# One-hot counting MLP: the head reordered, one chunk of weights unsplit instead of two, counting bursts moved within each tile

### What does this kernel compute?

```python
def _L0_rec_ref(x, W1, b1, W2, b2):
    B, M, N, D, C = (1024, 100, 5000, 256, 625)
    b, n = (x.shape[0], W1.shape[1])
    bipr = jnp.zeros((b, n + 1), jnp.float32)
    bipr = bipr.at[jnp.arange(b)[:, None], x].set(1.0)
    bipr = bipr[:, :-1]
    h = bipr @ W1.T + b1
    return h @ W2.T + b2
```

### What does the change do?

Head: tile 0's digits are made in SBUF, their high digits are widened by ScalarE instead of VectorE, and all of tile 0's one-hot rows come before tile 1's digits, which VectorE now cuts and widens itself. The ids arrive in two pieces instead of three. Fewer matmuls warm TensorE up. ScalarE splits chunks 1 and 2 earlier. Chunk 8 is split too, and only chunk 9 used whole. Tile 1's four bursts go between chunks of tile 0's first layer. From tile 1 on, one-hot rows are made in three blocks (64, 32, 32 rows) instead of two, the counting bursts come later among the 40 steps, and the places of transposes, second layer and halves shift with them.

```diff
 COUNT_STEPS = len(STEPS)
 BURSTS = COUNT_STEPS // COUNT_SLOTS
 FIRST_BLOCKS = [(0, 32), (32, 64), (64, 96), (96, 128)]
-BLOCKS = [(0, 64), (64, 128)]
+BLOCKS = [(0, 64), (64, 96), (96, 128)]
 CHUNKS = 10
 CHUNK_HI = HI // CHUNKS
-WHOLE_CHUNKS = [8, 9]
-FIRST_HI_BEFORE = [14, 22, 30, 36]
-HI_BEFORE = [11, 19, 28, 35]
-WARM_UP = 20
+WHOLE_CHUNKS = [9]
+FIRST_HI_BEFORE = [26, 29, 34, 39]
+HI_BEFORE = [24, 31, 35, 38]
+WARM_UP = 14
 KEEP_WARM = 8
-assert len(HI_BEFORE) == BURSTS and TILES % 2 == 0
+assert len(HI_BEFORE) == len(FIRST_HI_BEFORE) == BURSTS and TILES % 2 == 0
 assert CHUNK_HI * CHUNKS == HI and 11 * HI <= BANK
...
         wrap_psum = digit_bank[0:IDS, TILE:2 * TILE]
         id_psum = digit_bank[0:IDS, 2 * TILE:3 * TILE].bitcast(i32)
+        low_psum = digit_bank[0:IDS, 3 * TILE:4 * TILE].bitcast(i32)
         acc = ctx.enter_context(nc.psum_tensor("acc", [TILE, 2 * BANK], f32))
         fin = ctx.enter_context(nc.psum_tensor("fin", [P, 2 * BANK], f32))
         fin_last = counts[:, 0:2].rearrange("p x n -> p (x n)")
...
         hT_psum = [acc[:, half * BANK:half * BANK + D].rearrange("p (c b) -> p c b", c=D_HALVES)
                    for half in range(2)]
-        ids_landed = [sem(f"ids_landed{n}") for n in range(3)]
+        ids_landed = [sem(f"ids_landed{n}") for n in range(2)]
         small_landed = sem("small_landed")
         w_landed = [sem(f"w_landed{c}") for c in range(CHUNKS)]
         const_made = sem("const_made")
         vec_chain = sem("vec_chain")
         digit_in_psum = sem("digit_in_psum")
         digits_int = sem("digits_int")
-        first_digits_ready = sem("first_digits_ready")
+        lows_first = sem("lows_first")
+        highs_first = sem("highs_first")
         digits_ready = sem("digits_ready")
         w_high_ready = sem("w_high_ready")
         w_low_ready = sem("w_low_ready")
...
         y_ready = sem("y_ready")
         y_stored = [sem(f"y_stored{half}") for half in range(2)]
-        pieces = [(0, TILE), (TILE, 2 * TILE), (2 * TILE, BATCH)]
+        pieces = [(0, TILE), (TILE, BATCH)]
         def rows_of(t):
             return slice(t * TILE, (t + 1) * TILE)
...
         def chunk(c):
             return slice(c * CHUNK_HI, (c + 1) * CHUNK_HI)
-        def widen(copy, t):
-            for ints, to in ((lows_i, lows), (ids_i, highs)):
-                last = copy(to[:, rows_of(t), :], ints[:, rows_of(t)].unsqueeze(2).broadcast_to([IDS, TILE, 2]))
-            return last
+        def widen(copy, to, ints, t):
+            return copy(to[:, rows_of(t), :], ints.unsqueeze(2).broadcast_to([IDS, TILE, 2]))
         block = ctx.enter_context(nc.Block())
         @block.sync
         def _(sp):
             for c in range(CHUNKS):
-                if c < 2:
-                    lo, hi = pieces[c]
-                    sp.dma_start(ids_i[:, lo:hi], ids[:, lo:hi]).then_inc(ids_landed[c], 16)
-                if c == 4:
-                    lo, hi = pieces[2]
-                    sp.dma_start(ids_i[:, lo:hi], ids[:, lo:hi]).then_inc(ids_landed[2], 16)
+                if c in (0, 4):
+                    lo, hi = pieces[c // 4]
+                    sp.dma_start(ids_i[:, lo:hi], ids[:, lo:hi]).then_inc(ids_landed[c // 4], 16)
                 sp.dma_start(w1_s[:, chunk(c), :], w1[:, chunk(c), :]).then_inc(w_landed[c], 16)
             sp.dma_start(w2_s[:, :, :], w2).then_inc(small_landed, 16)
             sp.dma_start(b1_s[:, :], b1).then_inc(small_landed, 16)
...
                     .then_inc(w_low_ready, 1)
-            pool.wait_ge(first_digits_ready, 1)
+            pool.wait_ge(lows_first, 1)
             for c in range(CHUNKS):
                 split_low(c)
         @block.vector
         def _(dve):
-            def cut(t):
+            def cut(t, wrap, x_new, low, high):
                 x = ids_i[:, rows_of(t)]
                 if t > 0:
                     dve.wait_ge(digits_int, t)
-                nc.vector.tensor_scalar(wrap_psum, x, 0.0, float(N_IDS + 1), ALU.is_lt, ALU.mult)\
-                    .then_inc(vec_chain, 1)
-                dve.wait_ge(vec_chain, 2 * t + 1)
-                nc.vector.tensor_tensor(id_psum, x, wrap_psum, ALU.add).then_inc(vec_chain, 1)
-                dve.wait_ge(vec_chain, 2 * t + 2)
-                nc.vector.tensor_scalar(lows_i[:, rows_of(t)], id_psum, LO - 1, None, ALU.bitwise_and)
-                nc.vector.tensor_scalar(x, id_psum, LO_BITS, None, ALU.arith_shift_right).then_inc(digits_int, 1)
+                nc.vector.tensor_scalar(wrap, x, 0.0, float(N_IDS + 1), ALU.is_lt, ALU.mult).then_inc(vec_chain, 1)
+                dve.wait_ge(vec_chain, 3 * t + 1)
+                nc.vector.tensor_tensor(x_new, x, wrap, ALU.add).then_inc(vec_chain, 1)
+                dve.wait_ge(vec_chain, 3 * t + 2)
+                nc.vector.tensor_scalar(low, x_new, LO - 1, None, ALU.bitwise_and).then_inc(vec_chain, 1)
+                nc.vector.tensor_scalar(high, x_new, LO_BITS, None, ALU.arith_shift_right).then_inc(digits_int, 1)
+            def cut_past_gpsimd(t):
+                cut(t, wrap_psum, id_psum, lows_i[:, rows_of(t)], ids_i[:, rows_of(t)])
             def one_hot(t, n):
                 lo, hi = blocks_of(t)[n]
                 if t > 0:
-                    if n == 0:
-                        dve.wait_ge(digits_ready, t)
+                    if n == 0 and t > 1:
+                        dve.wait_ge(digits_ready, t - 1)
                     dve.wait_ge(counted, (t - 1) * COUNT_STEPS + hi // 32 * COUNT_SLOTS)
                 rows = slice(t * TILE + lo, t * TILE + hi)
                 for digits, at, width in ((lows, 0, LO), (highs, LO, HI)):
+                    if t == 0 and n == 0 and digits is highs:
+                        dve.wait_ge(highs_first, 1)
                     last = nc.vector.tensor_tensor(
                         hot[:, lo:hi, at:at + width].rearrange("m b (v w) -> m b v w", w=2),
                         digits[:, rows, :].unsqueeze(2).broadcast_to([IDS, hi - lo, width // 2, 2]),
...
             nc.vector.tensor_copy(digit_bank[:, 0:LO // 2].bitcast(i32), digit[:, :].bitcast(i32))\
                 .then_inc(digit_in_psum, 1)
             dve.wait_ge(ids_landed[0], 16)
-            cut(0)
+            first_low, first_high = lows_i[:, rows_of(0)], ids_i[:, rows_of(0)]
+            cut(0, first_low.bitcast(f32), first_high, first_low, first_high)
             dve.wait_ge(digit_in_psum, 1)
-            dve.wait_ge(digits_int, 1)
-            widen(nc.vector.tensor_copy, 0).then_inc(first_digits_ready, 1)
-            dve.wait_ge(first_digits_ready, 1)
-            one_hot(0, 0)
-            one_hot(0, 1)
+            dve.wait_ge(vec_chain, 3)
+            widen(nc.vector.tensor_copy, lows, first_low, 0).then_inc(lows_first, 1)
+            dve.wait_ge(lows_first, 1)
+            for n in range(len(FIRST_BLOCKS)):
+                one_hot(0, n)
             dve.wait_ge(ids_landed[1], 16)
-            cut(1)
-            one_hot(0, 2)
-            one_hot(0, 3)
-            one_hot(1, 0)
-            dve.wait_ge(ids_landed[2], 16)
-            cut(2)
-            one_hot(1, 1)
+            cut(1, wrap_psum, id_psum, low_psum, id_psum)
+            dve.wait_ge(vec_chain, 6)
+            widen(nc.vector.tensor_copy, lows, low_psum, 1).then_inc(lows_first, 1)
+            dve.wait_ge(digits_int, 2)
+            widen(nc.vector.tensor_copy, highs, id_psum, 1).then_inc(highs_first, 1)
+            dve.wait_ge(lows_first, 2)
+            dve.wait_ge(highs_first, 2)
+            for n in range(len(BLOCKS)):
+                one_hot(1, n)
+            cut_past_gpsimd(2)
             dve.wait_ge(small_landed, 3 * 16)
             for t in range(TILES - 1):
+                if t == 0:
+                    add_halves(t)
                 if t + 2 < TILES:
                     one_hot(t + 2, 0)
-                add_halves(t)
+                if t > 0:
+                    add_halves(t)
                 if t + 3 < TILES:
-                    cut(t + 3)
+                    cut_past_gpsimd(t + 3)
                 if t + 2 < TILES:
                     one_hot(t + 2, 1)
+                    one_hot(t + 2, 2)
                     finish(t)
             add_halves(TILES - 1)
             finish(TILES - 2)
...
         def _(act):
             def widen_tile(t):
                 act.wait_ge(digits_int, t + 1)
-                widen(lambda to, ints: nc.scalar.activation(to, ints, ACT.Copy), t).then_inc(digits_ready, 1)
+                copy = lambda to, ints: nc.scalar.activation(to, ints, ACT.Copy)
+                if t > 0:
+                    widen(copy, lows, lows_i[:, rows_of(t)], t)
+                widen(copy, highs, ids_i[:, rows_of(t)], t).then_inc(highs_first if t == 0 else digits_ready, 1)
             def split_high(c):
                 act.wait_ge(w_landed[c], 16)
...
                                                 bias=b1_s[:, c:c + 1])
                 last.then_inc(hT_ready, 1)
+            def burst_to_bits(t, burst):
```

(68 more changed lines are left out.)

### Where does the old version spend its time?

One profiled execution on the slowest core, in us unless ns is written; L12 is line 12 of the kernel. 1 busy time (PEld: TensorE's weight loads), 2 busy tenths in 40 slices (PEclk: granted clock), 3 DMA queues, 4 the chain that ended last, 5 costly groups with the idle time before them and its releaser, 6 DMA issues.

```text
span 143.5 us, 3428 instructions
## 1 busy us (share of the span) xinstructions
PE 136.8 (95%) x1520; PEld 110.0 (77%) x1520; DVE 110.4 (77%) x88; ACT 66.8 (47%) x145; POOL 24.4 (17%) x17
## 2 busy tenths in 40 slices
PE   5999979999999999999999999999999999999991
PEld 5998868887877787687867886878688877888840
DVE  2999999999996999698979897989989882010022
ACT  3249799908261726253543455344615360621110
POOL 2157789996000000000000000000000000000000
PEclk9999999999999999999999999999999999999999
DMA  3999992000001000020002000200020001000004
GB/s 74 324 329 322 346 366 92 0 0 5 0 5 61 28 7 0 18 78 0 0 5 89 0 5 0 89 5 0 0 94 0 0 5 60 29 5 0 0 15 164
DMA packets 7352, 9.39 MB, mean 65 GB/s; under 512 B 638, under 2 KB 5958, under 8 KB 7338
## 3 DMA queue, kind: packets, MB, share of 16 engines
q1 hardware_dynamic: 7338, 9.18, 19.5%
HBM read 6.61 MB, written 2.56 MB: 64 GB/s over the span
## 4 chain that ended last, share of the span: by engine, by line
PE 83%; DVE 7%; issue 4%; ACT 2%; DMA 1%; DVEq 0%
PE acc L355 46%; PE counts L338 16%; PE fin L387 11%; PE acc L371 5%; DVE hot L210 5%; PE acc L366 2%; ACT bits L286 2%; DMA ids_i<-ids 1%; PE counts L387 1%; PE acc L382 1%; DVE y L267 0%; DVE digit_bank L196 0%; DVE lows_i L198 0%; DVE digit_bank L193 0%; DVE ids_i L199 0%
## 5 line engine op out<-in xcount | busy, mean ns | idle before, releaser
L210 DVE TENSOR_TENSOR hot<-lows,digit_bank 100x8192 bf16<-100x8192 bf16 (+1 forms) x18 | 70.9, 3938 | 0.0
L355 PE MATMUL acc<-w_parts,bits 128*128 128x512 f32 x280 | 70.5, 399 | 0.0
L286 ACT ACTIVATE bits<-counts 128x440 fp32r<-128x440 f32 (+1 forms) x96 | 44.4, 545 | 40.1 <-PE counts L338 40.1
L355 PEld LDWEIGHTS acc<-w_parts,bits 128*128 128x128 f32 x280 | 50.2, 188 | 10.2 <-ACT bits L286 0.4
L338 PEld LDWEIGHTS counts<-hot 100*128 100x128 bf16 x1024 | 29.1, 96 | 6.8 <-issue 5.5
L338 PE MATMUL counts<-hot 100*128 100x40 bf16 x1024 | 31.7, 180 | 0.8 <-DVE hot L210 0.4
L177 POOL TENSOR_TENSOR w_parts<-w_place,w_parts 128x1024 fp32r<-128x1024 f32 x10 | 23.6, 2379 | 9.2 <-ACT w_parts L278 9.2
L210 DVE TENSOR_TENSOR hot<-highs,digit_bank 100x2560 bf16<-100x2560 bf16 (+1 forms) x18 | 24.0, 1333 | 0.0
L387 PE MATMUL fin<-w_s,hT 128*128 128x512 f32 (+1 forms) x56 | 16.9, 441 | 0.0
L222 DVE TENSOR_TENSOR h<-acc,h_high 128x256 f32<-128x256 f32 x8 | 3.4, 423 | 17.3 <-ACT h_high L295 17.3
L344 PE MATMUL fin<-ident 128*128 128x128 f32 x88 | 13.2, 317 | 1.7 <-POOL ident L170 1.7
(11 more groups left out here) (21 smaller groups left out, 25.9 us busy)
## 6 DMA issues: line engine op xcount, KB each, us to landing
w_place<-w SPq DMA_DIRECT2D x10, 512.0 KB, 9.2
out<-y SPq DMA_DIRECT2D x7, 312.5 KB, 2.3
w_s<-w SPq DMA_DIRECT2D x1, 625.0 KB, 8.2
b_s<-b SPq DMA_DIRECT2D x1, 312.5 KB, 8.0
ids_i<-ids SPq DMA_DIRECT2D x1, 300.0 KB
out<-y SPq DMA_DIRECT2D x1, 256.0 KB, 2.0
ids_i<-ids SPq DMA_DIRECT2D x2, 50.0 KB
out<-y SPq DMA_DIRECT2D x1, 56.5 KB, 1.9
```

What stands on the lines that cost most here:

```text
L210: last = nc.vector.tensor_tensor(hot[:, lo:hi, at:at + width].rearrange("m b (v w) -> m b v w", w=2), digits[:, rows, :].unsqueeze(2).broa ...
L286: nc.scalar.activation(bits[:, t % 2, :, lo:hi], counts[:, step % COUNT_SLOTS, 0:(hi - lo) * HI].rearrange("p (b k) -> p k b", k=HI), ACT. ...
L355: last = nc.tensor.matmul(acc[:, half * BANK:(half + 1) * BANK], bits[:, half, k, :], w_parts[:, k].rearrange("p x d -> p (x d)"), start=( ...
```

### How fast was the old version?

| what | before |
| --- | --- |
| time, median of three runs | 145.19 us (145.1 to 145.25) |
| profiled execution: its own time / its span | 145.28 us / 143.5 us |
| TensorE matmul busy | 136.8 us, 95% of the span |
| VectorE busy | 110.4 us, 77% |
| of it one-hot rows, low / high digits, all 8 tiles | 70.9 / 24.0 us |
| ScalarE busy | 66.8 us, 47% |
| chain that ended last, by engine | PE 83%, DVE 7%, issue 4%, ACT 2% |
| granted TensorE clock, mean | 0.999 of full speed |

### Did it help?

The edit cost 0.84% of the run time.

The changed kernel takes 146.38 us (median; 146.27 to 146.49) against 145.15 us of the kernel before: a ratio of 1.0084, 95% interval 1.0067 to 1.0102. It is slower by about 1.2 us, less than 1%, and the interval leaves out 1. The profiled execution took 146.37 us, with a span of 144.6 us against 143.5.

What follows compares the result with a forecast made beforehand. From about 19 us TensorE's in-order matmuls were taken to set the time, ahead of that VectorE's one-hot rows. 145.2 - 2.1 (head) + 3.7 (stalls) = 146.8 us, range 145.4 to 147.8.

Steps and rivals of the forecast that it cites:

- The head is shorter by about 2.9 us at the start of tile 1's first layer: Head, up to tile 1's first layer: shorter VectorE path, split chunk 8 and spread bursts start that layer about 2.9 us earlier.
- About 0.9 us of it is lost again as tile 2's one-hot rows wait for tile 0's halves: Start of tile 2: its one-hot rows wait for tile 0's halves, about 0.9 us lost, first layer about 2.0 us earlier.
- Two steps instead of five stall each of tiles 3 to 7 by 0.7 us: Behind the last burst: too few steps cover ScalarE's bits, so TensorE stalls about 0.7 us for each of tiles 3 to 7.
- 0.1 us more for four tiles, where ScalarE widens digits between closer bursts: Four of tiles 3 to 7: 0.1 us more stall each, where ScalarE widens digits between closer bursts.
- The sum: Whole kernel: 145.2 - 2.1 + 3.7 = 146.8 us; chance of slower 0.80.
- The strongest other side: bits that come soon enough, 142.8 us: Tile starts: two steps cover ScalarE's bits, only the head's gain is left, 142.8 us; chance of faster 0.14.

### Why was the prediction right, and which of its terms were off?

The change made the kernel slower, 146.38 us against 145.15, where 146.8 had been forecast. The main cause: TensorE counts a tile's one-hot rows in four bursts, slipped in among the 40 steps of the first layer of the tile before. From tile 3 on, the last of these bursts comes after 38 of the 40 steps instead of after 35. The counted tile's own first layer, which comes next, needs the 0/1 bits that ScalarE makes from that burst. From the burst's first matmul to the release by the last bits it takes 1.76 us (62.24 to 64.00 in the changed kernel); the burst itself is 0.82 and two steps are 0.56, so TensorE runs dry for 0.38 us. This lengthened each of five tiles from 15.15 to 15.80 us and took back more than the head, the part up to tile 2, had won. Moved alone, in the kernel before, this last burst made it 148.69 us (145.16 without); put back to 35 in the changed kernel, with the three bursts ahead of it three or four steps earlier as well, it gave 143.05.

Point by point:

- *The head is shorter by about 2.9 us at the start of tile 1's first layer.* It was 2.94 us (35.00 to 32.06). The parts were shared out differently: tile 0's first layer started 1.68 us earlier, not 1.3. Tile 1's digits, no longer between tile 0's one-hot rows, gave 1.05 us of the 1.06 that had been counted (from the first one-hot block to tile 0's last burst 11.86 us instead of 12.91). The first one-hot block also began at 3.94 instead of 4.57 us: the first ids landed 0.1 us sooner, the digits made in SBUF took 0.22 to 0.29 us an operation instead of 0.28 to 0.30 through PSUM and started closer together, and one widening had gone to ScalarE. From there to tile 1 another 1.26 us were won, not 1.55. The one more chunk of weights that is split gave its 0.75, and tile 1's bursts, spread between chunks, took 3.27 us instead of 4.37 with their waits for counting slots, so 1.1 and not 0.8 were won there. Against that, 0.16 us went into more breaks between runs of steps, and 0.43 us of waiting were left at the end: tile 1's last burst too has only two steps behind it, and its bits end at 31.96 us. That the parts still came to 2.94 is luck, as one was 0.4 us too small and the other 0.3 too large.
- *About 0.9 us of it is lost again as tile 2's one-hot rows wait for tile 0's halves.* About 0.7 us were lost (2.94 to 2.25). From the addition of tile 0's halves on, VectorE worked without a break from 33.28 to 46.01 us, on tile 2's one-hot rows and for 1.06 us on tile 3's digits, and tile 2's last burst started behind them. With that burst after 35 steps instead of 39, TensorE waited 0.88 us for one-hot rows instead, and about 0.2 us were won in the trace (146.12 us, which the noise does not tell from 146.38). So VectorE holds most of this, as said, and the one step left behind the burst some of it, which the prediction had not counted.
- *Two steps instead of five stall each of tiles 3 to 7 by 0.7 us.* In the changed kernel it was 0.65. In the kernel before, with only the last burst moved, it was 0.70 with two steps left, and with four left 0.26 where 0.25 had been read from the single wait of tile 2. This was the term that decided the sign, and it came from one small row of the trace before: a run of 15 steps that took 3.77 us where 16 took 3.73. With five steps left no wait for bits is seen at these starts.
- *0.1 us more for four tiles, where ScalarE widens digits between closer bursts.* This step failed: nothing of it was there. All five intervals from the last burst to the next tile's first layer are 1.76 us (62.24 to 64.00, and 125.43 to 127.19 for the last, where nothing is widened any more). ScalarE was idle for 0.17 us ahead of the last burst's bits, so the widening was already done.
- *The sum.* Forecast -2.1 + 3.7; measured -2.1 (the head alone, with the later bursts put back) and about +3.3. The terms as they had been named do not add up to that: five times 0.7 and four times 0.1 are 3.9 and not 3.7, the head had been put at 2.0 and not 2.1, and with them the forecast would have been 147.1 us. The 3.9 is 0.65 too much, 0.4 of it the failed step above and 0.25 five times 0.05. So the slip in the sum hid part of that miss, and 146.8 is nearer than its terms.
- *The strongest other side: bits that come soon enough, 142.8 us.* It would have been the time of the head's gain alone; 143.05 us was reached when five steps were left.

VectorE's new waits, 5.2 us for widened digits, and its smaller blocks are the visible novelty on the page, and they are not the cause: with the bursts earlier and 4.1 us of those waits still there, the kernel took 143.05 us and a tile 15.14.

How large the stall is can't be read from one row. At the same release the weight loads show 0.81 us of idle time and the matmuls 0.38, and the period grew by 0.65. The 40 steps of a tile take 9.74 us in five runs (5.74 + 1.63 + 1.02 + 0.79 + 0.56) instead of 9.41 in four, so 0.33 us of the loss sit inside rows that count as busy; the transposes add 0.04, and the second layer takes 0.09 less. Nor can it be had by adding up busy rows: with four steps behind the burst, burst and steps take 0.82 + 1.02 = 1.84 us, more than the 1.76 to the release, and still 0.26 us a tile were lost. The Trainium skill, Perfetto Trace Analysis, section "Tensor Engine Instruction (MATMUL, LD_WEIGHTS)", says that the profiler estimates a matmul's end from its size and does not observe it. No run here can show that estimate itself. The trace does show that rows of matmuls overlap, as a step's row lasts 0.40 us on average where steps follow each other every 0.23, so the difference of periods is what counts here, not the listed idle time. The Trainium skill, TensorE: Matmul & The Clock Gate, section "Step-by-step: what each phase is for", says that weight loads are pulled ahead of running matmuls while matmuls keep their order. The trace agrees in that weight loads stood idle for 0.81 us where matmuls stood for 0.38.

### What carries over to other kernels?

When work for the next tile is slipped into an in-order stream, count what stands behind the last piece: it has to cover the time from that piece to the end of what another engine makes of it, and a little more (here 0.8 us of burst and almost 1 us for bits: five steps of 0.23 us were enough, four still cost 0.26 us a tile and two 0.70). A schedule that suits the first tiles, whose one-hot rows come late, should not be given to all tiles: here the later bursts cost 0.65 us in each of five tiles. In a stream that is bound by one engine, look in the trace for a place where the margin is already a little short; its small wait gives the price of moving a piece further.

### What did the runs show that had not been expected?

Each break in the run of steps costs about 0.1 us: in the changed kernel 2, 3 and 4 steps took 0.56, 0.79 and 1.02 us, so 0.23 a step and 0.1 for the start. The second layer took 2.15 us where it came right behind steps of the first layer, and 2.24 in the kernel before, where it came behind a counting burst; no run here separates the reasons.
